# A mixture of experts behind a graph layer: the tokens' write, the order of W2 and the next expert's weight split are moved

### Which function is being tuned?

```python
N_NODES, EMBED_DIM, N_EDGES = 6250, 512, 100000
D_MODEL, D_FF, NUM_EXPERTS, TOP_K = 512, 256, 8, 2

xn = layernorm(x)
x = x + gnn(xn, W, b, edges) + linear_attention(xn, ...)     # 16 heads
x = x + ffn(layernorm(x))

def ffn(x):
    top_logits, top_idx = top_k(x @ Wg, 2)
    top_w = softmax(top_logits)
    combine = sum(one_hot(top_idx, 8) * top_w[..., None], axis=-2)
    for e in range(8):
        h = silu(x @ W1[e]) @ W2[e]          # 512 -> 256 -> 512
        out = out + combine[:, e:e + 1] * h
    return out
```

### What does the change do?

Three moves, all in the experts' stage; the arithmetic is the same. VectorE writes the tokens behind the low parts of the next pair's x instead of at the start of the pair, and its wait for the free slot moves with it. TensorE takes W2 with the inner half `f` outside and the two halves `n` of the rows inside, so that both halves of y are complete at the end. The split of the next expert's weights into high and low parts, done once in the first pair of an expert, moves behind that pair's eviction of y, on ScalarE and on VectorE.

```diff
--- before.py
+++ after.py
@@ -897,10 +897,16 @@
                         product(pe, ps_h[f][:, 0:2 * P], [w[:, :, f * P:(f + 1) * P] for w in w1_t[b]], x_t
                                 ).then_inc(h_ready, 1)
                     turn_rows(g + 1)
-                    for n in (0, 1):
-                        pe.wait_ge(y_set[n], g + 1)
-                        product(pe, ps_y[n][:, :], [part[:, :, n * P:(n + 1) * P] for part in s_t], w2_t[b], chunks=FC,
-                                ready=lambda f: pe.wait_ge(s_lo_set, FC * g + f + 1)).then_inc(y_ready, 1)
+                    for f in range(FC):
+                        pe.wait_ge(s_lo_set, FC * g + f + 1)
+                        for n in (0, 1):
+                            if f == 0:
+                                pe.wait_ge(y_set[n], g + 1)
+                            for k, m in ((1, 0), (0, 1), (0, 0)):
+                                last = pe.matmul(ps_y[n][:, :], s_t[k][:, f, n * P:(n + 1) * P], w2_t[b][m][:, f, :],
+                                                 start=f == 0 and k == 1, stop=f == FC - 1 and k + m == 0)
+                            if f == FC - 1:
+                                last.then_inc(y_ready, 1)
 
                 turn_rows(0)
                 with pe.Fori(0, NEXP // 2) as j:
@@ -939,13 +945,13 @@
                         act.copy(s_t[0][:, f, :], s[:, f, :]).then_inc(s_hi_set, 1)
                     for n in (0, 1):
                         high_x(g + 1, n)
-                    if following is not None:
-                        high_weights(*following)
                     act.wait_ge(y_ready, 2 * g + 1)
                     act.wait_ge(y_free, use + 2)
                     act.wait_ge(weight_set, g + 2)
                     act.activation(y[:, bass.ds(use % 2 + 2 * b, 1), 0, :].rearrange("p a d -> p (a d)"), ps_y[0][:, :], ACT.Copy,
                                    scale=weight[:, 0:1]).then_inc(y_set[0], 1)
+                    if following is not None:
+                        high_weights(*following)
 
                 def expert(e, b, following):
                     first, end = pairs_of_expert(act, e)
@@ -995,9 +1001,7 @@
                     copy_meta(g + 1, bass.ds((g + 1) % 4, 1))
                     dve.wait_ge(squashed_set, g + 1)
                     dve.wait_ge(y_set[0], g + 1)
-                    dve.wait_ge(y_free, use + 2)
                     dve.wait_ge(meta_copied, g + 1)
-                    dve.tensor_copy(tokens[:, bass.ds(use % 2 + 2 * b, 1), :], meta[:, now, :, 0]).then_inc(tokens_set, 1)
                     dve.tensor_scalar(side[:, :], meta[:, now, :, 1].rearrange("p a n -> p (a n)"),
                                       pair_mark[:, bass.ds(g, 1)], 0.5, ALU.is_equal, ALU.subtract).then_inc(weight_step, 1)
                     dve.wait_ge(weight_step, 2 * g + 1)
@@ -1011,12 +1015,14 @@
                                           ).then_inc(s_lo_set, 1)
                     for n in (0, 1):
                         low_x(g + 1, n)
-                    if following is not None:
-                        low_weights(*following)
+                    dve.wait_ge(y_free, use + 2)
+                    dve.tensor_copy(tokens[:, bass.ds(use % 2 + 2 * b, 1), :], meta[:, now, :, 0]).then_inc(tokens_set, 1)
                     dve.wait_ge(y_ready, 2 * g + 2)
                     dve.wait_ge(weight_set, g + 2)
                     dve.tensor_scalar(y[:, bass.ds(use % 2 + 2 * b, 1), 1, :].rearrange("p a d -> p (a d)"), ps_y[1][:, :],
                                       weight[:, 1:2], None, ALU.mult).then_inc(y_set[1], 1)
+                    if following is not None:
+                        low_weights(*following)
 
                 def expert(e, b, following):
                     first, end = pairs_of_expert(dve, e)
```

### What did one profiled run look like?

How to read it: one execution, slowest core, us unless ns; L and a number is a source line. 1 busy time by engine, 2 the same in 40 slices (tenths; PEclk the granted TensorE clock), 3 DMA queues, 4 the chain that set the end, 5 groups by cost and what they waited for, 6 DMA issues and landing times. The chain is left out here.

```text
span 2318.0 us, 41860 instructions
## 1 busy us (share of the span) xinstructions
PE 1842.6 (79%) x9801; PEld 1340.3 (58%) x9802; DVE 1282.4 (55%) x2921; ACT 554.3 (24%) x1147; POOL 1283.9 (55%) x1252
## 2 busy tenths in 40 slices
PE   1860888999999999999997999997931667777786
PEld 1750555555555556566655777776621556666665
DVE  3888344444454555555556999997540334344433
ACT  0644111111111111111112222222620333334332
POOL 0321777777777777777772555555576233333333
PEclk9999999999999999999998999999975889999998
DMA  4406777777777777777773333333377666667665
GB/s 152 137 1 244 236 236 234 232 235 236 232 233 235 236 233 233 232 230 235 236 220 104 109 110 112 113 113 125 153 273 236 122 121 127 129 130 133 112 113 101
DMA packets 166729, 407.62 MB, mean 176 GB/s; under 512 B 22699, under 2 KB 26796, under 8 KB 166702
## 3 DMA queue, kind: packets, MB, share of 16 engines
q0 software_dynamic: 87264, 261.88, 43.6%
q1 hardware_dynamic: 66018, 119.79, 15.3%
q10 hardware_dynamic: 13420, 25.65, 3.0%
HBM read 300.80 MB, written 106.44 MB: 176 GB/s over the span
## 5 line engine op out<-in xcount | busy, mean ns | idle before, releaser
L1499 POOL DMA_INDIRECT gathered<-gather_table,src_now x784 | 749.9, 957 | 288.5 <-issue 275.4
L1533 PE MATMUL ps_sum<-gathered,one_hot 128*128 128x512 f16 x1952 | 460.9, 383 | 75.9 <-DMA gathered<-gather_table,src_now 36.1
L1619 DVE TENSOR_SCALAR one_hot<-iota,tile_start,dst_col 128x128 bf16 x976 | 247.0, 337 | 242.2 <-issue 242.2
L1533 PEld LDWEIGHTS ps_sum<-gathered,one_hot 128*128 x1952 | 176.2, 98 | 320.0 <-issue 138.3
L855 POOL DMA_INDIRECT out<-y,row_tokens x116 | 181.6, 1566 | 313.9 <-ACT y L947 260.6
L1607 DVE TENSOR_TENSOR acc<-acc,ps_sum x245 | 168.6, 688 | 240.6 <-PE ps_sum L1533 238.2
L142 PE MATMUL ps_qv<-w_qkv_thi,xn_tlo 128*128 128x512 f32 x392 | 174.0, 444 | 0.0
L247 POOL TENSOR_TENSOR acc<-proj_t,g 128x512 f32 (+1 forms) x49 | 63.5, 1297 | 168.9 <-DVE g L365 168.9
L142 PE MATMUL ps_qv<-w_qkv_thi,xn_thi 128*128 128x512 f32 x392 | 156.0, 398 | 0.0
L142 PE MATMUL ps_qv<-w_qkv_tlo,xn_thi 128*128 128x512 f32 x392 | 156.0, 398 | 0.0
L491 POOL DMA_INDIRECT sorted_rows<-acc,place x98 | 96.3, 983 | 49.4 <-issue 28.3
(11 more groups left out here) (313 smaller groups left out, 4252.5 us busy)
## 6 DMA issues: line engine op xcount, KB each, us to landing
rows<-sorted_rows SPq DMA_DIRECT2D x55, 516.0 KB, 4.7
gathered<-gather_table,src_now POOLq DMA_INDIRECT x784, 3.8
q_rows<-q ACTq DMA_DIRECT2D x49, 256.0 KB, 3.7
proj_rows<-q_rows SPq DMA_DIRECT2D x49, 256.0 KB, 2.7
out<-acc SPq DMA_DIRECT2D x49, 256.0 KB, 2.0
x_rows_b<-in_x SPq DMA_DIRECT2D x48, 256.0 KB
proj_t<-in_x SPq DMA_DIRECT2D x48, 256.0 KB, 2.9
acc<-in_x ACTq DMA_DIRECT2D x6, 1792.0 KB, 16.7
```

What stands on the lines that cost most here:

```text
L1499: pool.indirect_dma_start(ring[:, g, e, :, :].rearrange("p a d -> p (a d)"), None, table, bass.IndirectOffsetOnAxis(src_now[b][:, g * GE + ...
L1533: last = pe.matmul(ps_sum[:, half, :], one_hot[:, half, e, :], ring[:, g, e, part, :], start=e == 0 and part == 0, stop=e == GE - 1 and pa ...
L1619: last = dve.tensor_scalar(one_hot[:, half, e, :], iota[:, :], start, dst_col[:, bass.ds(at * GE + e, 1)], ALU.add, ALU.is_equal)
```

### How fast was the old version?

| | us |
|---|---|
| median of 3 runs | 2313.8 (2313.48 to 2314.71) |
| the profiled execution | 2319.8, its span 2318.0 |
| busy in the span: TensorE | 1842.6 (79%) |
| busy in the span: VectorE | 1282.4 (55%) |
| busy in the span: GpSimd | 1283.9 (55%) |
| busy in the span: ScalarE | 554.3 (24%) |
| W2 products of the even experts, first kind: busy, idle before | 53.6, 60.2 |
| the scatter-add to the output: busy, idle before | 181.6, 313.9 |
| y's second half, evicted by VectorE: busy, idle before | 39.8, 118.3 |

### What did the forecast say?

The prediction took a closed loop through y's free slot, 8.80 us a pair, as the bound. Opening it to 7.6 us saves about 1.2 us in each of 50 pairs, 60 us: 2254 us, range 2228 to 2284 us.

### Faster or slower?

New time over old: 0.9633, so faster.

The kernel takes 2229.17 us (median of 4 runs, 2226.58 to 2232.35) where the kernel before took 2314.26 us: a ratio of 0.9633, 95% interval 0.9616 to 0.965, or 85.1 us less. The time lies in the predicted range, 1.2 us above its lower end, and the gain is larger than the 60 us of the sum.

The account below looks back on a forecast made before the run.

Parts of the forecast that it names:

- the 60 us of the sum: Experts' stage: predicted total gain, about 1.2 us for each of 50 pairs, as a pair goes from 8.80 to 7.6 us.
- The main cause: Experts' stage: VectorE's wait for a free y slot stands ahead of the low parts of s, closing a loop of 8.80 us.
- The clock was held fixed: TensorE in the experts' stage: own work of 6.75 us a pair at full clock, 7.3 us at the granted 0.92.
- The idle time taken off TensorE: TensorE ahead of W2: nearly all of 107.4 us, in 50 waits for the low part, goes off the path.
- The load of rows is the next bound: Single rows buffer: 6.9 us a pair, 8.3 us with the longest landing; interleaved with TensorE's work, estimated 7.6 us.
- The weight split is even: First pair of an expert: the moved split blocks the next pair's s instead of y, taken as no net cost.
- The later first half of y costs only GpSimd: W2 by inner halves: the first half of y comes later and delays only GpSimd, which has slack.
- The slower end, 2321 us: Denser scatter-adds stretch rows' landing until pairs take 8.8 us; the split costs about 1 us in 7 experts; slower: chance 0.05.

### Why the prediction had the direction and range right, and some of its terms wrong

**The main cause is as forecast.** VectorE's write of the tokens waited for a free slot, and the low parts of s stood behind it, so W2, y's eviction, the scatter-add and the freeing of the slot made one closed loop of 8.80 us. Moving the tokens' write alone behind the low parts took the kernel from 2314.16 to 2209.85 us, 104.3 us less. The other two moves take part of it back: W2 by inner halves 6.7 us on top of that (2216.53 us), and the weight split behind y's eviction 12.6 us more (2229.17 us). The three differences add up to the gain of the change, 104.3 - 6.7 - 12.6 = 85.0 us.

**Luck kept the time in the range.** The prediction took the two other moves as costing nothing and gave 2254 us, with 2228 us as the lower end. Without their cost the kernel takes 2209.85 us, 18 us below that end. The main move was sized too small, 60 us in place of 104.3 us, and the 19.3 us that the other two cost, put at nothing, brought the time back to 2229.17 us.

**The clock was held fixed, and it moved.** The prediction took TensorE's granted clock as 0.92 on both sides, and based the gain on the pair of 8.80 us, which is a pair at full clock. The mean pair was 9.58 us, mainly because W2 often ran at the lower of the two levels, 1.2 in place of 2.4 GHz: the 31 steps from eviction to eviction with W2 at the higher level took 8.6 us by mean, the 21 with W2 at the lower one 10.4 us by median, and one of these 21.4 us. One such pair of the kernel before, ahead of it the stop for the low part (start, duration):

```profile
2096.42 0.53 PE L142 MATMUL ps_y<-w_0hi,s_tlo 128*128 128x512 f32 x1 [2.05 <-DVE s_tlo L1010]
2096.76 0.61 PE L142 MATMUL ps_y<-w_0lo,s_thi 128*128 128x512 f32 x1
2097.17 0.63 PE L142 MATMUL ps_y<-w_0hi,s_thi 128*128 128x512 f32 x1
2097.60 0.63 PE L142 MATMUL ps_y<-w_0hi,s_tlo 128*128 128x512 f32 x1
```

And the same products of an ordinary pair after the change:

```profile
2127.12 0.50 PE L906 MATMUL ps_y<-w_0hi,s_tlo 128*128 128x512 f32 x1 [0.28 <-DVE s_tlo L1014]
2127.46 0.40 PE L906 MATMUL ps_y<-w_0lo,s_thi 128*128 128x512 f32 x1
2127.70 0.40 PE L906 MATMUL ps_y<-w_0hi,s_thi 128*128 128x512 f32 x1
2127.93 0.40 PE L906 MATMUL ps_y<-w_0hi,s_tlo 128*128 128x512 f32 x1
```

They start 0.43 us apart in the first and 0.23 us apart in the second. Before, the stop ahead of W2 had a median of 2.04 us, and products at the low clock followed 22 of 53 stops; after, 35 stops of over 0.3 us are left, with a median of 0.71 us, and such products followed 3 of them. With W2 by inner halves alone the stops had a median of 2.75 us, 26 of 53 were followed by such products, and the stage's granted clock was 0.88. The clock goes with the stops in these kernels; no run changed the stops and nothing else. The Trainium skill (TensorE: Matmul & The Clock Gate, section HAM oscillation — how this bites in real kernels) says that a TensorE which waits between short bursts of matmuls keeps falling back to the low clock, in its example with waits of about 3 to 5 us; the trace agrees, with a granted clock of 0.90 over the stage before and 0.96 after, and shows it with shorter waits. The same products cost TensorE 393.69 us before and 366.34 us after, 27.35 us less, which the sum of 60 us did not hold.

**The idle time taken off TensorE was about right in size, by other terms.** The prediction said that nearly all of TensorE's waiting for the low part would leave the path (107.4 us from 1830 us on, 120.5 us over the whole stage), and that the load of rows would give some back. In the changed kernel 45.1 of the 120.5 us stay, and 7.5 us of waiting for rows at the transposes are new; over the stage TensorE is idle 65.85 us less. 65.85 + 27.35 = 93.2 us is the whole difference of the two profiled stages. A pair went from 9.58 to 7.92 us, 1.66 us less, where 1.2 us had been forecast, from 8.80 to 7.6 us. The end of that step was right for the tokens' move, which alone gives pairs of 7.59 us; its start was 0.78 us too low, and the other two moves took 0.33 us back. One gain of 7.7 us was in no term: the first eviction of the stage came earlier, as TensorE's first W2 no longer stopped 9.51 us for GpSimd's opening scatter-adds; 1.5 us of it is an earlier start of the stage.

**The load of rows is the next bound, as forecast, and not alone.** A load of whole rows landed in 4.8 us by median, before the change and with the tokens' move alone; then VectorE's waits for it add up to 75.2 us, and to 77.0 us in the changed kernel, where they were below 6 us before. With half of the bytes in each load the landing took 4.0 us, and the kernel went from 2229.17 to 2206.72 us, 22.5 us less and about half of what 0.8 us in each of 53 pairs would give. The place of the meta copy (VectorE's copy of the few columns behind a row's 512 features, its token among them) at the head of VectorE's pair looked like part of the bound; with it moved behind the low parts the kernel took 2224.45 us, 4.7 us less and within the intervals, and TensorE's waits only changed their place (45.1 + 7.5 us with the copy at the head, 23.9 + 29.0 us without).

**"The weight split is even" was wrong.** It was taken to block the next pair's s instead of y, one for the other. With the slot's loop open the two are not alike: the next pair's meta copy stands behind the split, and SyncE loads the next rows only after that copy. In the trace of the changed kernel the chain goes that way behind one split, with a load that took 6.58 us, and the two pairs after it took 8.9 and 8.1 us. The move cost 12.6 us on top of the other two, and 6.1 us by itself in the kernel before.

**"The later first half of y costs only GpSimd" held only loosely.** The inner halves of W2 complete the first half of y later. In the open loop they cost 6.7 us on top of the tokens' move (2216.53 in place of 2209.85 us); with the loop closed they cost 52.5 us, as all twelve products then lie between the freed slot and the scatter-adds. The 6.7 us are near the noise, as the intervals of the two ratios just overlap, and what causes them is open.

**The slower end, 2321 us, did not come.** It was to come from scatter-adds that stretch the load of rows. The DMA engines' share rose from 0.65 to 0.76, and the landing of rows stayed at 4.8 us by median where the tokens' move alone raised the share most, to 0.82 in one stretch. The trace of the changed kernel has no landing times; without the split's move, the nearest kernel to it, the median was 5.0 us.

### What carries over to other kernels?

Put a wait for a buffer to come free directly ahead of the write that needs the buffer: an instruction with such a wait at the head of an in-order engine closes a loop through all work behind it. Size the gain from the mean step of the stage and not from a clean one, and look whether TensorE's clock can rise with it: here it did, as the stops got fewer and shorter. A change of several moves should be priced move by move against the loop that is open after the main one: here two of the three moves cost 19.3 of the 104.3 us that the third gained.

### What the hardware did that was not expected

The granted clock of the stage rose from 0.90 to 0.96 with more work per microsecond, and reached 1.00 in four of the five stretches of 60 us from 1900 to 2200 us, where it was at most 0.94 before. And a load of rows with half the bytes landed only 0.8 us sooner, 4.0 in place of 4.8 us. The Trainium skill (DMA: Bandwidth & Descriptors, section Anatomy of one DMA — SWDGE (gpsimd) path) describes for the path issued from GpSimd a fixed part of about 2 us for each DMA, mostly the confirmation of the last byte; these loads are issued by SyncE, and they too show a part that doesn't shrink with the bytes, as an estimate 4.8 - 2 * 0.8 = 3.2 us from the two landings. The number of rows, 256, and the scatter-adds beside them are the same in both loads, so what these cost lies in the 3.2 us too.
